# Row halves for two heads' score matmuls, the maxima's rows first in each half, and the maxima's split on GpSimd

## The chip, the cores and the metric

One Trainium2 chip, all 8 of its cores (two dies of four). Each core works on two of the 16 batch elements and nothing is exchanged between cores. The time is the device time of the slowest core, in microseconds; three runs of the kernel before gave 796.87 to 799.58 us, median 797.9.

## The reference

Four small transformer layers one after the other, on x of 16 x 256 x 128 (float32) with a context of 16 x 1601 x 128. Every attention has 16 heads of 8 dimensions. They are five attention jobs per batch element (`p` in the code) and a linear attention at the end:

```
L0: x = LN(x + mha(x, x))            # p=0, self
    x = LN(x + mha(x, ctx))          # p=1, cross, 1601 keys
    x = LN(x + relu(x@w1+b1)@w2+b2)
L1: x = x + attend(LN(x), causal)    # p=2, self, causal
    x = x + attend(LN(x), ctx)       # p=3, cross
    x = x + ffn(LN(x))
L2: x = LN(x + attend(x, ctx, mask)) # p=4, cross, masked, with an additive mask term
L3: x = LN(x + linear_attention(x, ctx))
```

In each attention the softmax is exp(score - row maximum), divided by its sum.

## The kernel before, in words

**Precision by parts.** Queries and keys are split into three bf16 parts each. Six products of parts are wanted, so a head of 8 dimensions takes 48 contraction rows (`HEAD_ROWS`, line 54): the keys' parts in the order `K_PART`, the queries' in the order `Q_PART`. The tile `kx` (128 partitions, 8 pairs of heads, keys) holds the even head of a pair in rows 0 to 47 and the odd one in rows 48 to 95. The tile `qx` (128, 16 heads, 256 queries) has one column block per head; the rows of the other head of the pair stay zero in it. Rows 96 to 98 (`MAX_ROW`, line 55) hold the negated row maxima in three bf16 parts, against ones in `kx`; rows 99 to 101 (`MASK_ROW`) hold ones in `qx` against the mask's parts in `kx`. The rest is zero. So one matmul over 128 rows gives scores minus maxima.

**The steps of an attention job** (names of tasks in the plan). Query projection `qproj` and split `qsplit` (VectorE, lines 1372 to 1383); store to DRAM `qstore` and spread into `qx` `qspread` (SyncE, lines 941 to 957); for keys `kproj`, `ksplit` (GpSimd for cross jobs, VectorE for self), `kstore`, `kspread` (GpSimd's queue for cross, lines 1527 to 1542). Then per quad of four heads:

- `mx`, `mxt`: maxima pass. TensorE computes raw scores with queries on the output's partitions, two fills of the three-bank ring `work` per task, one per head of the pair (line 1073; 512 columns each for cross jobs); VectorE reduces each bank to maxima (lines 1338, 1344, 1347). `mxt` does the last 65 keys. A cross quad has 12 `mx` and one `mxt`.
- `nm`: VectorE reduces the partial maxima (line 1356) and splits the result into three bf16 parts with four operations of 128x8 (lines 1364 to 1371).
- `mt`: TensorE transposes the parts onto partitions 96 to 98 of two ring banks (line 1103), ScalarE casts them into `qx` (line 1209).
- `st`: TensorE computes scores minus maxima with keys on the output's partitions, both heads of a pair in one matmul of 512 columns, two key tiles per step (line 1004), ScalarE takes the exponential of the 1024 columns (line 1189). Causal jobs add a mask by an identity matmul (lines 1008 and 1090).
- `pv`: value matmuls, four heads in four column strips of 32 (line 1025), float32. `qc` copies the sums out.

After the four quads come sums, output projection, norm and feed-forward in small dependent steps.

**Order.** `make_plan` (from line 320) is a list scheduler over estimated costs (`stages`, from line 148) and priorities (`URGENCY`). It yields one list, `PLAN`, and every engine runs its share of it in that order, waiting on semaphores. GpSimd's share holds the setup, cross `ksplit`, `kstore`, `kspread` (with a wait for the last score matmul of the cross job before), the mask's parts `amask`, the norms' powers and `phik1`. A quad's maxima may be prepared up to two quads ahead (`quad_slot`).

**Clearing.** In the setup VectorE zeroes `qx` of batch 0 and GpSimd that of batch 1, and SyncE's task `clear` copies constants into rows 96 to 127 of `kx` and rows 99 to 101 of `qx`. Only masked jobs use all 128 rows in the maxima pass, so only they need rows 96 to 98 of `qx` zero: VectorE clears them (line 1383).

## Time and profile before

| | |
|---|---|
| median of 3 runs (lowest, highest) | 797.9 us (796.87, 799.58) |
| span of the profiled execution, slowest core | 797.5 us |
| spans of the 8 cores | 789.4 to 797.5 us |
| mean granted TensorE clock, slowest core | 0.906 |
| TensorE busy | 674.8 us (85%) |
| VectorE busy | 562.6 us (71%) |
| ScalarE busy | 457.2 us (57%) |
| GpSimd busy | 132.2 us (17%) |

The profile is of one execution, on its slowest core; the profiled execution's own time is its span, 797.5 us. PE is TensorE's matmuls, PEld its weight loads, DVE VectorE, ACT ScalarE, POOL GpSimd, SP SyncE. Busy time of PE comes from pipelined matmuls whose ends are modelled. The granted clock is a share of 2.4 GHz.

### The profile page before, as it was taken

The numbers are of one execution on the slowest core, as the hardware profiler recorded it, in microseconds if no ns is written. First come the engines' busy times: TensorE is split into PE (matmuls) and PEld (weight loads), VectorE is DVE, ScalarE is ACT, GpSimd is POOL, SyncE is SP. The second block draws the span as 40 slices with busy tenths as digits, with TensorE's granted clock in tenths as the row PEclk, the third lists the DMA queues.
The fourth block names the chain that finished last, engine by engine and source line by source line (L and its number), as shares of the span: only waits on it lengthen the run. The fifth ranks groups of instructions, "written<-read, shape, count | busy, mean of one in ns | idle before, by whom it ended". The sixth has DMA issues, their size and how long they took to land.

```text
span 797.5 us, 13987 instructions; the slowest of 8 cores (789.4 to 797.5 us)
## 1 busy us (share of the span) xinstructions
PE 674.8 (85%) x5356; PEld 299.3 (38%) x5356; DVE 562.6 (71%) x1138; ACT 457.2 (57%) x599; POOL 132.2 (17%) x182
## 2 busy tenths in 40 slices
PE   4575657999999999927799989999999899998982
PEld 2333322333354354323354433543335334332321
DVE  4532849888878977216876888868887887889804
ACT  3253420687776666811276747766776576765780
POOL 4423420032013300000000350107000220000000
PEclk8877866899999999976599999999999999999995
DMA  6899760503071600080220150643109120000000
GB/s 154 194 160 194 159 123 0 192 5 124 2 120 46 199 5 2 20 145 0 60 62 1 53 154 1 105 128 101 44 17 154 42 41 1 1 2 7 2 1 7
DMA packets 36103, 56.40 MB, mean 71 GB/s; under 512 B 2248, under 2 KB 29482, under 8 KB 35908
## 3 DMA queue, kind: packets, MB, share of 16 engines
q0 software_dynamic: 5280, 29.69, 18.3%
q1 hardware_dynamic: 30470, 24.89, 12.4%
q10 hardware_dynamic: 288, 0.95, 0.4%
q8 instruction: 42, 0.69, 0.4%
q14 instruction: 23, 0.19, 0.1%
HBM read 33.02 MB, written 20.54 MB: 67 GB/s over the span
## 4 chain that ended last, share of the span: by engine, by line
PE 44%; DVE 13%; ACT 4%; issue 3%; DMA 3%; POOL 0%; DVEq 0%; POOLq 0%; SPq 0%; ACTq 0%
PE out_bank L1025 13%; PE score L1004 12%; PE work L1073 11%; DVE part_max L1344 6%; DMA qx<-q_parts 2%; ACT probs L1189 2%; ACT qx L1209 2%; PE work L1090 1%; PE score L1008 1%; PE work L1137 1%; PE work L1144 1%; PE work L1055 1%; PE work L1103 1%; PE work L1131 1%; PE work L1110 1%
## 5 line engine op out<-in xcount | busy, mean ns | idle before, releaser
L1344 DVE TENSOR_REDUCE part_max<-work 128x1 f32<-128x512 f32 x576 | 367.0, 684 | 91.1 <-PE work L1073 88.2
L1189 ACT ACTIVATE probs<-score 128x1024 f32<-128x1024 f32 (+1 forms) x344 | 338.5, 1022 | 137.7 <-PE score L1004 120.3
L1073 PE MATMUL work<-kx,qx 96*128 96x512 bf16 (+4 forms) x896 | 233.0, 347 | 49.7 <-DMA qx<-q_parts 17.9
L1004 PE MATMUL score<-qx,kx 128*128 128x512 bf16 (+1 forms) x688 | 203.6, 394 | 5.6 <-ACT qx L1209 3.6
L1025 PE MATMUL out_bank<-probs,vx 128*9 128x256 f32 (+1 forms) x2752 | 188.8, 386 | 1.3 <-ACT probs L1189 1.1
L1073 PEld LDWEIGHTS work<-kx,qx 96*128 96x128 bf16 (+1 forms) x896 | 71.4, 101 | 183.0 <-issue 71.1
L1025 PEld LDWEIGHTS out_bank<-probs,vx 128*9 128x9 f32 (+1 forms) x2752 | 60.4, 90 | 101.3 <-issue 59.4
L1004 PEld LDWEIGHTS score<-qx,kx 128*128 128x128 bf16 (+1 forms) x688 | 64.4, 102 | 81.7 <-issue 14.7
L1209 ACT CAST qx<-work 3x512 bf16<-3x512 f32 x80 | 46.3, 578 | 51.1 <-PE work L1103 45.6
L1347 DVE TENSOR_REDUCE neg_max<-work 128x2 f32<-128x512 f32 x64 | 41.1, 686 | 39.2 <-PE work L1073 32.0
L1568 POOL TENSOR_SCALAR var_eps<-mean_var 128x2 f32<-128x2 f32 x16 | 3.6, 223 | 389.9 <-DVE mean_var L1435 389.9
L1103 PE MATMUL work<-ident_bf,max_part 128*3 128x128 bf16 x320 | 29.2, 237 | 14.5 <-DVE max_part L1371 12.2
L1103 PEld LDWEIGHTS work<-ident_bf,max_part 128*3 128x3 bf16 x320 | 20.4, 90 | 32.6 <-issue 20.8
L858 POOL TENSOR_TENSOR k_full<-k_full,k_part 128x400 f32<-128x400 f32 (+1 forms) x24 | 22.7, 945 | 59.1 <-ACT k_part L1257 59.0
L1537 POOL DMA_DIRECT2D kx<-k_parts x12 | 7.8, 656 | 130.0 <-PE score L1004 112.5
L1406 DVE RECIPROCAL recip<-work 128x16 f32<-128x16 f32 x20 | 5.1, 254 | 30.9 <-PE work L1110 30.4
L1203 ACT COPY quad_out<-out_bank 128x256 f32<-128x256 f32 x32 | 11.9, 373 | 22.1 <-PE out_bank L1025 20.1
L860 POOL TENSOR_TENSOR k_part<-k_full,k_part 128x400 bf16<-128x400 f32 (+1 forms) x24 | 22.0, 917 | 0.7
L1338 DVE TENSOR_REDUCE part_max<-work 128x4 f32<-128x260 f32 x48 | 18.3, 423 | 4.0 <-PE work L1073 2.1
L1266 ACT COPY x_t<-work 128x256 f32<-128x256 f32 x8 | 3.0, 374 | 30.7 <-PE work L1131 30.5
L1050 PE MATMUL work<-ctx_n,w_next 128*128 128x400 f32 (+1 forms) x16 | 11.1, 815 | 8.2 <-DMA ctx_n<-in_ctxT_dram 8.2
L1266 ACT COPY yt<-work 128x256 f32<-128x256 f32 x6 | 2.3, 376 | 26.3 <-PE work L1131 26.3
(135 smaller groups left out, 515.1 us busy)
## 6 DMA issues: line engine op xcount, KB each, us to landing
kx<-k_parts POOLq DMA_DIRECT2D x12, 1200.8 KB, 16.1
k_parts<-k_part POOLq DMA_DIRECT2D x6, 1200.8 KB, 7.5
k_parts<-k_part POOLq DMA_DIRECT2D x6, 800.5 KB, 6.6
ctx_n<-in_ctxT_dram SPq DMA_DIRECT2D x5, 800.5 KB, 8.4
qx<-q_parts SPq DMA_DIRECT2D x20, 192.0 KB, 4.0
k_parts<-k_part POOLq DMA_DIRECT2D x6, 400.2 KB, 5.9
q_parts<-q_part SPq DMA_DIRECT2D x10, 192.0 KB, 3.0
w_rest<-in_w_rest_dram SPq DMA_DIRECT2D x2, 930.0 KB, 8.5
```

The lines of the kernel that those rows point to most:

```text
L858: ops.tensor_tensor(f, f, part[:, 0, :], ALU.subtract).then_inc(split.sem, 1)
L860: ops.tensor_tensor(part[:, 2, :], f, part[:, 1, :], ALU.subtract).then_inc(split.sem, 1)
L1004: last = nc.tensor.matmul(score[n % 2][0:m, x, :, :], kx[k, j.b][:, pr, 128 * tl:128 * tl + m], qx[j.b][:, 2 * pr:2 * pr + 2, :], start=Tr ...
L1025: last = nc.tensor.matmul(out_bank[HEAD_SUMS * h4:HEAD_SUMS * h4 + VW, :], vx[k, j.b][0:m, tl, 4 * quad + h4, :], probs[0:m, slot, pair if ...
L1073: return nc.tensor.matmul(o_, qx[j.b][0:rows, h, 128 * i:128 * i + 128], kx[k, j.b][0:rows, h // 2, at:at + n], start=True, stop=j.p != CA ...
L1103: last = nc.tensor.matmul(banks[x][MAX_ROW:MAX_ROW + 3, at:at + 128], max_part[:, slot, i, 2 * x + a, :], ident_bf[:], start=True, stop=Tr ...
L1189: nc.scalar.activation(probs[0:m, n % PROB_SLOTS, :, :, :], score[n % 2][0:m], ACT.Exp).then_inc(probs_ready.sem, 1)
L1203: nc.scalar.copy(sums[:, quad, :], out_bank[:]).then_inc(quad_copied.sem, 1)
L1209: nc.scalar.copy(qx[j.b][MAX_ROW:MAX_ROW + 3, h:h + 2, :], work[ring.bank(fill)][MAX_ROW:MAX_ROW + 3, :].rearrange("p (h n) -> p h n", h=2 ...
L1338: nc.vector.tensor_reduce(part_max[:, slot, a::2, :, MCHUNKS], s[:, 0:2 * QT * MTAIL].rearrange("q (p i n) -> q p i n", p=2, i=QT), AX_X, ...
L1344: nc.vector.tensor_reduce(part_max[:, slot, h4, i, c:c + 1], s[:], AX_X, ALU.max).then_inc(free, 1)
L1347: nc.vector.tensor_reduce(neg_max[:, slot, :, h4:h4 + 1], s[:].rearrange("q (i n) -> q i n", i=QT), AX_X, ALU.max, negate=True).then_inc(f ...
```

## The change

Each head of a pair gets a half of the array's rows of its own (`HALF = 64`). In each half rows 0 to 2 hold the maxima's parts, rows 3 to 5 the mask's rows (`PART_ROWS = 6`), and rows 6 to 53 the head's 48 rows (`ALL_ROWS = 54`). `qx` shrinks to one column block per pair (128, 8, 256), as no rows of another head must be zero. A maxima task issues one matmul of 512 columns per half; a score step issues four of 256 columns, alternating between the halves, each half with its own bank. All jobs use all 54 rows in the maxima pass, so every job but the first of a batch element needs the maxima's rows zero; GpSimd clears them with two memsets in its share of `qspread`. The transposes of a quad's maxima go to partitions 0 and 64 of a single bank. The four splitting operations move from VectorE to GpSimd; VectorE keeps the reduction of the partial maxima for cross jobs. The causal mask is added first, with one identity matmul of 512 columns per bank. The planner's costs follow, so the order of the tasks changes too.

```diff
-MAX_ROW = 2 * HEAD_ROWS
-MASK_ROW = MAX_ROW + 3
+HALF = 64
+PART_ROWS = 6
+ALL_ROWS = PART_ROWS + HEAD_ROWS
@@ work_fills
-    if t[0] in ("mx", "mxt", "mt"):
+    if t[0] in ("mx", "mxt"):
         return [t + (0,), t + (1,)]
@@ stages
     if name == "qsplit":
-        return [("dve", 3.2 if masked(j) else 1.2)]
+        return [("dve", 1.8)]
     if name == "mx":
-        return [("pe", 0.86 if j.p == CAUSAL else 0.43), ("dve", 1.2)]
+        return [("pe", 0.7 if j.p == CAUSAL else 0.26), ("dve", 1.28)]
     if name == "mxt":
-        return [("pe", 0.22), ("dve", 0.68)]
+        return [("pe", 0.15), ("dve", 0.78)]
     if name == "nm":
-        return [("dve", 1.12)]
+        return [("dve", 0.25 if cross else 0.02), ("pool", 1.7)]
     if name == "mt":
-        return [("pe", 0.5), ("act", 1.0)]
+        return [("pe", 0.5), ("act", 1.2)]
     if name == "st":
-        return [("pe", 0.9 if j.p == CAUSAL else 0.44), ("act", 0.92)]
+        return [("pe", 0.7 if j.p == CAUSAL else 0.28), ("act", 0.99)]
@@ sync, clear
-                    sp.dma_start(kx[k, j.b][MAX_ROW:128, :, :], rest_bf[:, 0:KEYS[k]].unsqueeze(1).to_broadcast([128 - MAX_ROW, NPAIR, KEYS[k]]))
+                    for a in range(2):
+                        sp.dma_start(kx[k, j.b][HALF * a:HALF * a + PART_ROWS, :, :],
+                                     const_bf[3:9, 0:KEYS[k]].unsqueeze(1).to_broadcast([PART_ROWS, NPAIR, KEYS[k]])).then_inc(keys_set[k][j.b], 16)
+                        if k == SELF:
+                            sp.dma_start(qx[j.b][HALF * a:HALF * a + PART_ROWS, :, :],
+                                         const_bf[0:6, 0:SQ].unsqueeze(1).to_broadcast([PART_ROWS, NPAIR, SQ])).then_inc(queries_set[j.b], 16)
@@ tensor, st
+                    if j.p == CAUSAL:
+                        for a in range(2):
+                            nc.tensor.matmul(score[n % 2][:, a, :, :], ident_bf[:], causal_k[:], start=True, stop=False)
...
-                        last = nc.tensor.matmul(score[n % 2][0:m, x, :, :], kx[k, j.b][:, pr, 128 * tl:128 * tl + m],
-                                                qx[j.b][:, 2 * pr:2 * pr + 2, :], start=True, stop=j.p != CAUSAL)
+                        for a in range(2):
+                            half = slice(HALF * a, HALF * a + ALL_ROWS)
+                            last = nc.tensor.matmul(score[n % 2][0:m, a, x, :], kx[k, j.b][half, pr, 128 * tl:128 * tl + m], qx[j.b][half, pr, :],
+                                                    start=j.p != CAUSAL, stop=j.p != CAUSAL or x == 1, tile_position=(HALF * a, 0))
@@ tensor, mx: wait before a job's first
-                            if masked(j):
-                                pe.wait_ge(max_cleared.sem, max_cleared.at(j))
+                            if j.p:
+                                pe.wait_ge(max_cleared[j.b].sem, max_cleared[j.b].at((j, 1)))
+                    def max_scores(o_, pair, a, i, at, n, stop=True):
+                        half = slice(HALF * a, HALF * a + ALL_ROWS)
+                        return nc.tensor.matmul(o_, qx[j.b][half, pair, 128 * i:128 * i + 128], kx[k, j.b][half, pair, at:at + n],
+                                                start=j.p != CAUSAL, stop=stop, tile_position=(HALF * a, 0))
@@ scalar, mt
+                    ring.wait_ready(act, fill)
+                    for a in range(2):
+                        nc.scalar.copy(qx[j.b][HALF * a:HALF * a + 3, 2 * quad:2 * quad + 2, :], 
+                                       bank[HALF * a:HALF * a + 3, :].rearrange("p (h n) -> p h n", h=2)).then_inc(max_placed.sem, 1)
@@ gpsimd
-            step(nc.gpsimd.memset(qx[1][:].rearrange("p h n -> p (h n)").bitcast(F32), 0.0))
+                elif name == "qspread" and j.p:
+                    wait_last_use(pool, before(j))
+                    pool.wait_ge(*own)
+                    for a in range(2):
+                        nc.gpsimd.memset(qx[b][HALF * a:HALF * a + 3, :, :].rearrange("p h n -> p (h n)").bitcast(F32), 0.0)\
+                            .then_inc(max_cleared[b].sem, 1)
+                elif name == "nm":
...
+                    nc.gpsimd.tensor_copy(part[0], whole).then_inc(max_split.sem, 1)
+                    nc.gpsimd.tensor_tensor(rest, whole, part[0], ALU.subtract).then_inc(max_split.sem, 1)
+                    nc.gpsimd.tensor_copy(part[1], rest).then_inc(max_split.sem, 1)
+                    nc.gpsimd.tensor_tensor(part[2], rest, part[1], ALU.subtract).then_inc(max_split.sem, 1)
```

Left out are waits (ahead of the split: for the reduction, and for the casts into `qx` of the quad two before; between its operations), index changes and the setup of the constants.

## Rows read from the trace of the kernel before

**Rows 1.** The page: busy us of each engine (share of the span) xinstructions.

```profile
PE 674.8 (85%) x5356; PEld 299.3 (38%) x5356; DVE 562.6 (71%) x1138; ACT 457.2 (57%) x599; POOL 132.2 (17%) x182
```

**Rows 2.** Busy us of each engine (xinstructions), granted clock, DMA share, GB/s, by stretch.

```profile
0.00:117.00 117.00, 65.45 (x371) 34.07 (x372) 55.35 (x107) 40.94 (x68) 45.02 (x64) 0.77 0.82 168
117.00:140.00 23.00, 18.70 (x70) 5.93 (x69) 20.24 (x42) 2.83 (x5) 0.95 (x2) 0.65 0.00 0
140.00:300.00 160.00, 155.06 (x1286) 68.03 (x1286) 132.53 (x268) 113.81 (x148) 27.39 (x38) 0.97 0.33 87
300.00:340.00 40.00, 37.27 (x364) 16.19 (x364) 18.44 (x43) 29.99 (x40) 2.30 (x4) 1.00 0.04 11
340.00:400.00 60.00, 35.60 (x146) 17.28 (x148) 33.26 (x79) 11.00 (x22) 2.80 (x6) 0.63 0.36 68
400.00:760.00 360.00, 342.57 (x2951) 149.72 (x2943) 294.66 (x574) 241.94 (x298) 51.87 (x64) 0.99 0.22 51
760.00:780.00 20.00, 16.89 (x173) 5.87 (x172) 1.10 (x4) 15.53 (x19) 0.00 (x0) 1.00 0.00 1
...
```

**Rows 3.** Chain of 335 to 402, longest piece: start us, us, what.

```profile
...
340.27 18.75 DMA qx<-q_parts
...
```

**Rows 4.** Timeline, one period: start us, us, engine, line, operation [idle before <-releaser].

```profile
...
667.07 1.05 PE L1025 MATMUL out_bank<-probs,vx 128*9 128x256 f32 x16
...
668.05 0.61 PE L1073 MATMUL work<-kx,qx 128*128 128x512 bf16 x2
...
668.48 2.58 DVE L1344 TENSOR_REDUCE part_max<-work 128x1 f32<-128x512 f32 x4 [0.23 <-PE work L1073]
668.50 1.03 PE L1004 MATMUL score<-qx,kx 128*128 128x512 bf16 x4
669.13 1.94 ACT L1189 ACTIVATE probs<-score 128x1024 f32<-128x1024 f32 x2 [0.88 <-PE score L1004]
...
669.36 0.60 PE L1073 MATMUL work<-kx,qx 128*128 128x512 bf16 x2
...
669.88 1.05 PE L1025 MATMUL out_bank<-probs,vx 128*9 128x256 f32 x16
...
```

**Rows 5.** The page, the value matmuls: xcount | busy us, mean ns | idle.

```profile
L1025 PE MATMUL out_bank<-probs,vx 128*9 128x256 f32 (+1 forms) x2752 | 188.8, 386 | 1.3 <-ACT probs L1189 1.1
```

**Rows 6.** Instructions on the maxima's parts: xcount, ns min/median/max.

```profile
...
L1364 DVE CAST max_part<-neg_max x40: 167/179/2991, 36.1 to 758.7; 128x8 bf16<-128x8 f32 x40
L1366 DVE TENSOR_TENSOR max_rest<-neg_max,max_part x40: 166/167/820, 36.3 to 759.0; 128x8 f32<-128x8 f32 x40
L1369 DVE CAST max_part<-max_rest x40: 178/180/830, 36.6 to 759.3; 128x8 bf16<-128x8 f32 x40
L1371 DVE TENSOR_TENSOR max_part<-max_rest,max_part x40: 172/173/1499, 36.8 to 759.5; 128x8 bf16<-128x8 f32 x40
...
```

**Rows 7.** Groups of GpSimd: xcount | busy us, mean ns | idle <-releasers.

```profile
...
L1571 POOL TENSOR_TENSOR rstd<-var_eps,half_neg 128x2 f32<-128x2 f32 x16 | 11.5, 717 | 1.3
...
L1537 POOL DMA_DIRECT2D kx<-k_parts x12 | 7.8, 656 | 130.0 <-PE score L1004 112.5 <-DMA k_parts<-k_part 17.5
...
L1498 POOL MEMSET qx<- 128x2048 f32 x1 | 1.8, 1805 | 0.3 <-POOLq L1640 0.3
...
```

**Rows 8.** Timeline of 96 to 124, GpSimd and VectorE at once.

```profile
...
101.14 3.08 POOL L1560 TENSOR_TENSOR k_part<-k_full,k_part 2x1601 bf16<-2x1601 f32 x1
101.26 2.99 DVE L1364 CAST max_part<-neg_max 128x8 bf16<-128x8 f32 x1
...
```

**Rows 9.** Transfers by line: xcount, KB each, median us to landing.

```profile
...
kx<-hid SPq DMA_DIRECT2D x2, 800.5 KB, 26.4
...
```

**Rows 10.** First splitting operation (L1364) of 400 to 760: us, busy (xcount).

```profile
...
400.00:760.00 360.00, 3.87 (x19) 0.99 0.22 51
...
```

**Rows 11.** By stretch, 4 us each, where the clock falls.

```profile
716.00:720.00 4.00, 2.46 (x23) 1.15 (x15) 3.66 (x13) 0.37 (x1) 0.06 (x1) 1.00 0.01 4
720.00:724.00 4.00, 2.05 (x11) 0.79 (x11) 3.58 (x12) 1.12 (x2) 0.87 (x2) 0.81 0.00 0
```

More of the change, by code:

```diff
@@ L154, in stages @@
     if name == "clear":
-        return [("sp", DMA_ISSUE), ("dma", 5.0 if cross else DMA_LATENCY)]
+        return [("sp", 2 * DMA_ISSUE), ("dma", 5.0 if cross else DMA_LATENCY)]
     if name == "load_ctx":
@@ L735, in build @@
         k_spread = {k: [Signal(sem(f"k_spread{k}{b}"), [(j, n) for j in key_jobs[k] if j.b == b
-                                                        for n in range(3 if masked(j) else 2)], 16)
+                                                        for n in range(4 if masked(j) else 2)], 16)
                         for b in range(B)] for k in KEYS}
-        max_cleared = Signal(sem("max_cleared"), [j for j in query_jobs if masked(j)])
         quads = [a[1:] for a in tasks("nm")]
@@ L741, in build @@
         max_split = Signal(sem("max_split"), [q + (n,) for q in quads for n in range(4)])
+        max_cleared = [Signal(sem(f"max_cleared{b}"), [(j, a) for j in query_jobs if j.b == b and j.p for a in range(2)]) for b in range(B)]
         max_placed = Signal(sem("max_placed"), [a[1:] + (n,) for a in tasks("mt") for n in range(2)])
@@ L1098, in _ @@
                     for x in range(2):
-                        ring.wait_free(pe, fills[x])
-                        for a in range(2):
-                            for i in range(QT):
-                                at = (a * QT + i) * 128
-                                last = nc.tensor.matmul(banks[x][MAX_ROW:MAX_ROW + 3, at:at + 128], max_part[:, slot, i, 2 * x + a, :], ident_bf[:],
-                                                        start=True, stop=True, tile_position=(0, MAX_ROW))
-                        last.then_inc(full[x], 1)
+                        for i in range(QT):
+                            for a in range(2):
+                                at = (x * QT + i) * 128
+                                last = nc.tensor.matmul(banks[0][HALF * a:HALF * a + 3, at:at + 128], max_part[:, slot, i, 2 * x + a, :], ident_bf[:],
+                                                        start=True, stop=True, tile_position=(0, HALF * a))
+                    last.then_inc(full[0], 1)
                 elif name[:3] == "tsu":
@@ L1205, in _ @@
                     quad = task[2]
-                    for x, fill in enumerate(fills):
-                        ring.wait_ready(act, fill)
-                        h = 4 * quad + 2 * x
-                        nc.scalar.copy(qx[j.b][MAX_ROW:MAX_ROW + 3, h:h + 2, :],
-                                       work[ring.bank(fill)][MAX_ROW:MAX_ROW + 3, :].rearrange("p (h n) -> p h n", h=2)).then_inc(max_placed.sem, 1)
-                        act.wait_ge(max_placed.sem, max_placed.at((j, quad, x)))
-                        act.sem_inc(ring.free[ring.bank(fill)], 1)
+                    ring.wait_ready(act, fill)
+                    for a in range(2):
+                        nc.scalar.copy(qx[j.b][HALF * a:HALF * a + 3, 2 * quad:2 * quad + 2, :],
+                                       bank[HALF * a:HALF * a + 3, :].rearrange("p (h n) -> p h n", h=2)).then_inc(max_placed.sem, 1)
+                    act.wait_ge(max_placed.sem, max_placed.at((j, quad, 1)))
+                    act.sem_inc(free, 1)
                 elif name == "vproj" and j.p not in bv:
@@ L1520, in _ @@
             assert done[0] == N_SETUP_POOL, done[0]
+            own = (setup_pool, N_SETUP_POOL)
             for task in PLAN:
@@ L1561, in _ @@
                     wait_apart(pool, amask_made, N_AMASK)
+                    own = (amask_made, N_AMASK)
                     nc.gpsimd.dma_start(amask_d, amask_part).then_inc(amask_stored, 16)
+                elif name == "nm":
+                    quad = task[2]
+                    slot, old = quad_slot(j, quad)
+                    if k == CROSS:
+                        pool.wait_ge(max_ready.sem, max_ready.at((j, quad)))
+                    else:
+                        wait_quad_maxima(pool, j, quad)
+                    if old is not None:
+                        pool.wait_ge(max_placed.sem, max_placed.at(old + (1,)))
+                    whole, rest = neg_max[:, slot], max_rest[:, slot]
+                    part = [max_part[:, slot, :, :, c] for c in range(3)]
+                    apart(pool)
+                    nc.gpsimd.tensor_copy(part[0], whole).then_inc(max_split.sem, 1)
+                    pool.wait_ge(max_split.sem, max_split.at((j, quad, 0)))
+                    nc.gpsimd.tensor_tensor(rest, whole, part[0], ALU.subtract).then_inc(max_split.sem, 1)
+                    pool.wait_ge(max_split.sem, max_split.at((j, quad, 1)))
+                    apart(pool)
+                    nc.gpsimd.tensor_copy(part[1], rest).then_inc(max_split.sem, 1)
+                    pool.wait_ge(max_split.sem, max_split.at((j, quad, 2)))
+                    nc.gpsimd.tensor_tensor(part[2], rest, part[1], ALU.subtract).then_inc(max_split.sem, 1)
+                    own = (max_split.sem, max_split.at((j, quad, 3)))
                 elif name[:2] == "ln":
```

115 lines of the change are left out of this document (44 added, 71 removed).

## The prediction

> **What bounds the kernel now.** I read the busy totals first, then a table by stretch, then one period of a full stretch, and last the groups and waits of the engines that the change loads or relieves. The totals [rows 1] show TensorE at 674.8 of 797.5 us and VectorE second at 562.6; averages hide that the bound changes by stretch. In the table by stretch [rows 2], 140 to 300, 300 to 340 and 400 to 760 (560 us, 70% of the span) are TensorE's: it is busy 155.06 of 160, 37.27 of 40 and 342.57 of 360 us, at a granted clock of 0.97 to 1.00 (the 2.4 GHz level), while VectorE is busy 132.53, 18.44 and 294.66 us. From 0 to 117 no engine is full and the DMA share is 0.82: this is the start, bound by transfers. From 117 to 140 VectorE is full (20.24 of 23). From 340 to 400 a transfer holds everything for 18.75 us [rows 3], then VectorE and a chain of small steps follow. From 760 to 780 only ScalarE (15.53) and TensorE (16.89) work; the last 18 us are one chain.
>
> One period of a full stretch is in [rows 4]. From one block of value matmuls (16, at 667.07) to the next (669.88) are 2.81 us. TensorE issues 16 value matmuls, 2 maxima matmuls, 4 score matmuls, 2 maxima matmuls: 0.98 + 0.45 + 0.86 + 0.52 us by the starts. VectorE does 4 reductions in 2.58 us and idles 0.23 us for TensorE; ScalarE does 2 exponentials in 1.94 us and idles 0.88 us. So TensorE is the bound by a thin margin: VectorE would be full at 2.58.
>
> **The score and maxima matmuls.** A 512-column matmul costs 0.86/4 = 0.215 us there. The change replaces two such maxima matmuls by two of 512 columns in the two row halves, and two score matmuls by four of 256 columns. If the halves overlap fully, a maxima pair takes 0.215 us instead of 0.43 and four score matmuls 0.215 instead of 0.43. The trace shows no matmul placed in row halves. The bounds are full overlap (0.215) and none (0.43, with more for the added weight loads should those not hide). The nearest row is the value block: 16 matmuls in four column strips, busy 1.05 us together [rows 4], against a mean of 386 ns for one [rows 5]; 16 x 0.386 is 6.2 us, so strips do run beside each other here. I take 0.26, near the overlap end. TensorE's period becomes 0.98 + 0.10 (the gap ahead of the value block, 0.52 - 0.43) + 4 x 0.26 = 2.12 us, below VectorE's 2.58. The causal job's identity matmuls (512 columns each, once per bank instead of two of 256) stay whole-array work, so it gains only on its score part.
>
> A whole-array matmul followed by the four-strip block costs that 0.1 us gap in [rows 4]. The Trainium skill, TensorEngine Tiling (Array Packing), section Key Properties, says that changing the tiling mode drains TensorE, not only changing tiles. By that rule each side of the causal identity matmuls, and of a projection placed between score matmuls, now pays a drain that it did not pay before. Priced with the 0.1 us gap, two hundred such changes would be 20 us of TensorE time, hidden while VectorE is the bound and paid where TensorE or a chain is; by the rule the time of the second rival below would be some 10 us later, 763.
>
> **VectorE.** The four small operations that split a quad's maxima go to GpSimd: 40 times 167 + 180 + 179 + 173 ns, 0.70 us undisturbed, with maxima up to 2.99 us [rows 6]. I take 0.75 us per quad outside the start. The reductions out of PSUM stay: 2.58/4 = 0.645 us each, nothing of them changes. The two cleared rows of masked jobs leave VectorE as well (two memsets), and of the two whole-tile memsets in the setup one was GpSimd's (1.8 us [rows 7]).
>
> **GpSimd.** It is busy 132.2 of 797.5 us. Its nearest small operation, 128x2, takes 717 ns [rows 7]. Four operations on 128x8 are therefore bounded at 0.7 us (VectorE's price) and 2.9 us (4 x 717) plus hops; I take 1.7. The maxima of a quad are prepared one quad ahead (two slots), and a quad takes about 15.5 us of reductions, so 1 us more between the last reduction and the transposes is hidden; without that lead it would cost 1 us x 40. Behind a waiting instruction GpSimd's queue stands still: it waited 112.5 us for the last score matmul of the job before and 17.5 us for stored keys ahead of the keys' spread [rows 7]. Splits written behind such a wait come late; those ahead do not, and the order is by expected time. The memsets of the maxima's rows (2 per job after the first, 3 x 1024 elements, at most 1.8 us each by the 128x2048 row) run beside the queries' store and spread, and come before the first maxima matmul; at nothing while that is so, at up to 3.6 us x 8 if they come after. Sharing with VectorE: a cast of 128x8 on VectorE took 2.99 us (median 0.18) while GpSimd's 3.08 us subtraction ran [rows 6, 8]. The Trainium skill, SBUF — State Buffer, section Who interferes with whom, says that a VectorE copy or cast in a two-port mode and a GpSimd operation exclude each other for a whole instruction. The trace agrees in that row (2.99 against 3.08 us); by the rule the moved casts no longer stall VectorE, which is worth up to 3 us at the start and is in none of the terms.
>
> **ScalarE.** Two casts of 3x512 per quad before and after; one bank of the ring is filled per quad instead of two. Price zero, bounds 0 and 0.2 us x 40: the first cast now waits for four more transposes of 128 columns, 4 x 0.215/4.
>
> **Start.** The two transfers that fill the unused rows of the cross keys move 800.5 KB each and land after 26.4 us [rows 9]; with 12 rows instead of 32 they move 300 KB each. One MB less in a stretch that moves 168 GB/s [rows 2] is at most 6 us; the least is 0, if other transfers set the end. I take 3. SyncE issues two more small transfers per clearing, off the path.
>
> **The sum.** Once VectorE is the bound, what share can it hold? In 117 to 140 it held 0.88 alone; now 0.83 and 0.82 beside TensorE's bound; in the period, 2.58 of 2.81 is 0.92. In-order queues and three shared banks cost something: I take 0.90, with ends 0.82 (no better than now) and 0.95.
> 140 to 300: 11 quads (the same view) x 0.75 = 8.3 less, (132.5 - 8.3)/0.90 = 138, a gain of 22.
> 400 to 760: 19 quads by the count of the first splitting operation [rows 10], 14.3 less, (294.7 - 14.3)/0.90 = 311.5, a gain of 48.5.
> 300 to 340: VectorE is not the bound; ScalarE's 29.99 us at 0.93 give 32.3, a gain of 7.7 (TensorE's 37.27, with 1.72 of each 2.81 us falling to 1.04, come to 28 and fit below).
> 760 to 780: ScalarE bound, a gain of 0.5.
> 0 to 140: a gain of 3. 340 to 400 and the tail: 0, their chains do not change.
> Together 81.7. Against it I set 5 us for TensorE's clock: it fell in four places in the full stretches, one of them 716 to 724, where TensorE was busy 2.46 of 4 us at 1.00 and the next 4 us were granted 0.81 [rows 11]; with more idle time in TensorE I let it fall about as often again, each time costing about 1.2 us (a period at the 1.2 GHz level, 2 x 2.12 less overheads, less the 2.7 it has). That gives 797.5 - 81.7 + 5 = 721 us. The span is 0.4 us below the median of the runs (797.9), so the same number stands for the median.
>
> **Rivals.**
> *The halves do not overlap.* Then TensorE stays the bound and the time is about 797.5, or up to 817 if added weight loads leave one more gap of 0.1 us in each of the 560/2.81 = 199 periods. Against it: the strips of the value block. The point from which it decides: TensorE's period passes VectorE's when a pair takes more than (2.6 - 1.08)/4 = 0.38 us.
> *The chains show.* With TensorE faster, the fixed chains between jobs (sums, projection, norm, query split, store, spread) are covered by less other work, in-order queues block each other, and VectorE holds only 0.84: 147.9 + 333.8 in place of 138 + 311.5, so 753. For it: the hole of 340 to 360 [rows 3], and VectorE's 0.82 now. Late splits behind a waiting GpSimd come under this too, each adding a few us.
> *TensorE's clock falls through the full stretches* (slower side). TensorE would be busy 2.12 of 2.7 us where it is now never idle; it was granted the full level through the stretches where it was full and lost it after places like 716 to 720 [rows 11]. Whether the new mix is full enough the rows don't tell. A period at the 1.2 GHz level takes about 3.9 us (twice the 1.94 that stream at best), 1.2 more than at the high level. There are about (138 + 311)/2.7 = 166 periods; from 64 of them at the low level the gain is gone, and at half of them the time is 721 + 100 = 820. Against it: a TensorE that is full at the low level regained the high one, since the stretch that 716 to 724 lies in has 0.99 as its mean [rows 2].
>
> **How the numbers follow.** The forecast (VectorE bound, share 0.87 to 0.95) has 0.60, with 700 to 738; the chains 0.24; no overlap 0.07; the clock 0.05; something else, such as queues standing behind GpSimd, 0.04. The range that leaves out the last cases: 693 to 768. About 0.3% (2.4 us) is what a measurement tells from no change. Faster: 0.60 + 0.24 and a little of the rest, 0.86. Same 0.05 and slower 0.09 come from no overlap and the clock.
>
> **What would show it.** Starts of the two maxima matmuls of a pair a few ns apart, and four score matmuls within about 0.25 us; a period of 2.6 to 2.7 us with VectorE's idle time under 0.15; TensorE's busy share near 0.8 and VectorE's near 0.72 of the span; no small VectorE operation on the maxima's parts; ScalarE's share in 300 to 340 above 0.9. Wrong would be: pair starts 0.2 us apart; waits of TensorE for the split or for the cleared rows of more than some 10 us in all; a granted clock below 0.9 in the full stretches.

## The result and the profile after

The changed kernel takes 807.67 us (804.94 to 808.75) against 797.38 us (796.44 to 799.58) for the kernel before in the same session: ratio 1.0118, 95% interval 1.0096 to 1.0139. The chip sometimes runs a program in a slower state; ratios here and below leave such runs out, medians are of all runs, so the two can differ by up to 1%. The changed kernel is slower; the forecast was 721 us, range 693 to 768. The profiled execution has a span of 805.2 us.

The page of the changed kernel, busy us of each engine, answers to [rows 1]:

```profile
PE 640.3 (80%) x5980; PEld 272.0 (34%) x5980; DVE 509.0 (63%) x976; ACT 450.7 (56%) x599; POOL 178.5 (22%) x359
...
L1340 DVE TENSOR_REDUCE part_max<-work 128x1 f32<-128x512 f32 x576 | 361.9, 682 | 141.9 <-PE work L1072 138.0
...
```

TensorE is busy 34.5 us less and VectorE 53.6 us less, and still the span grew by 7.7 us. VectorE comes out near the forecast (0.72 of 721 us are 519), TensorE far above it (0.8 of 721 us are 577), in part because a matmul counts for longer where the granted clock is low. VectorE's reductions now wait 138.0 us in all for a maxima matmul.

The same table by stretch as [rows 2], of the changed kernel (busy us and xinstructions of PE, PEld, DVE, ACT, POOL; granted clock; DMA share; GB/s):

```profile
0.00:117.00 117.00, 62.52 (x422) 30.97 (x422) 39.22 (x75) 42.64 (x71) 52.23 (x97) 0.70 0.77 158
...
140.00:300.00 160.00, 140.69 (x1319) 56.84 (x1319) 115.95 (x217) 103.03 (x136) 36.41 (x72) 0.84 0.37 87
300.00:340.00 40.00, 38.33 (x434) 15.21 (x434) 20.46 (x40) 31.54 (x41) 3.44 (x17) 0.97 0.01 2
340.00:400.00 60.00, 30.32 (x183) 14.68 (x175) 22.20 (x55) 11.85 (x21) 6.75 (x11) 0.64 0.38 54
400.00:760.00 360.00, 322.46 (x3269) 137.72 (x3268) 276.34 (x512) 237.53 (x302) 75.44 (x150) 0.89 0.25 55
...
```

In the full stretches VectorE holds 115.95/160 = 0.72 and 276.34/360 = 0.77, where the forecast set 0.90, and the granted clock is 0.84 and 0.89 instead of 0.97 and 0.99. No engine is full.

The longest transfers on the chain of waits of the changed kernel (start us, us, what), which answer to [rows 3], and under them the queues and issues of 346 to 370 (queue: packets, MB, share; issue: count, KB each, median us to landing):

```profile
93.80 24.20 DMA qx<-q_parts
...
347.86 22.13 DMA q_parts<-q_part
370.68 4.12 DMA qx<-q_parts
...
q0 software_dynamic: 416, 2.46, 74.7%
q1 hardware_dynamic: 816, 0.39, 11.5%
...
kx<-k_parts POOLq DMA_DIRECT2D x2, 1200.8 KB, 18.2
...
q_parts<-q_part SPq DMA_DIRECT2D x1, 128.0 KB, 21.7
...
```

A 128 KB transfer of queries takes 21.7 us while GpSimd's queue moves 2.4 MB of the next job's keys. Near 340 us the kernel before had such a wait too, for the queries' spread ([rows 3]: 18.75 us). The one at 94 us is not in its chain in that size: TensorE waited 3.7 us for the queries there. Last, the timeline of the changed kernel after a quad's end (start us, us, engine, line, operation, [idle before it <- what ended it]):

```profile
204.31 7.27 DVE L1340 TENSOR_REDUCE part_max<-work 128x1 f32<-128x512 f32 x12 [0.16 <-PE work L1072]
204.35 0.19 POOL L1564 CAST max_part<-neg_max 128x8 bf16<-128x8 f32 x1 [10.75 <-DVE neg_max L1350]
...
206.85 0.39 PE L1072 MATMUL work<-kx,qx 54*128 54x512 bf16 x1 [0.21 <-DVE part_max L1340]
...
210.52 1.90 PE L1022 MATMUL out_bank<-probs,vx 128*9 128x256 f32 x16
...
212.99 3.76 DVE L1340 TENSOR_REDUCE part_max<-work 128x1 f32<-128x512 f32 x6 [1.41 <-PE work L1072]
...
214.06 1.05 PE L1022 MATMUL out_bank<-probs,vx 128*9 128x256 f32 x16
...
215.80 1.05 PE L1022 MATMUL out_bank<-probs,vx 128*9 128x256 f32 x16
...
218.49 1.05 PE L1022 MATMUL out_bank<-probs,vx 128*9 128x256 f32 x16
...
```

VectorE has twelve reductions one after the other and TensorE waits for it. Then the clock falls (0.78 granted from 208 to 212) and a value block takes 1.90 us instead of the 1.05 of [rows 4]. From that block to the next are 3.54 us, and VectorE stands 1.41 us of them for TensorE; from 215.80 to 218.49, with the same work and the full clock, are 2.69 us. So a fall of the clock costs 0.85 us here.

### The profile page after: what moved, and what is told of

It reads as the page before. It is cut to its first block, busy times and chain, and to the rows that moved or that the text cites. A ratio compares the mean times of both kernels' runs of the same rounds, so it can differ in the third digit from the quotient of the medians.

```text
span 805.2 us, 15227 instructions; the slowest of 8 cores (795.5 to 805.2 us)
## 1 busy us (share of the span) xinstructions
PE 640.3 (80%) x5980; PEld 272.0 (34%) x5980; DVE 509.0 (63%) x976; ACT 450.7 (56%) x599; POOL 178.5 (22%) x359
## 4 chain that ended last, share of the span: by engine, by line
PE 54%; DVE 16%; DMA 14%; ACT 8%; issue 5%; SPq 1%; POOL 1%; ACTq 0%; POOLq 0%; DVEq 0%
PE out_bank L1022 19%; PE work L1072 11%; DVE part_max L1340 11%; PE score L1004 9%; DMA q_parts<-q_part 5%; DMA qx<-q_parts 4%; ACT probs L1186 3%; DMA k_parts<-k_part 3%; PE work L1052 2%; PE work L1047 2%; ACT qx L1205 2%; PE work L1086 2%; DMA ctx_n<-in_ctx_dram 1%; PE work L1148 1%; PE work L1141 1%
## 5 line engine op out<-in xcount | busy, mean ns | idle before, releaser
L1340 DVE TENSOR_REDUCE part_max<-work 128x1 f32<-128x512 f32 x576 | 361.9, 682 | 141.9 <-PE work L1072 138.0
L1186 ACT ACTIVATE probs<-score 128x1024 f32<-128x1024 f32 (+1 forms) x344 | 333.8, 1023 | 89.0 <-PE score L1004 82.1
L1072 PE MATMUL work<-kx,qx 54*128 54x512 bf16 (+2 forms) x896 | 210.3, 371 | 77.4 <-DMA qx<-q_parts 45.2
L1022 PE MATMUL out_bank<-probs,vx 128*9 128x256 f32 (+1 forms) x2752 | 202.7, 410 | 11.3 <-ACT probs L1186 6.7
L1004 PE MATMUL score<-qx,kx 54*128 54x256 bf16 (+1 forms) x1376 | 143.0, 297 | 10.3 <-ACT probs L1186 6.4
L1072 PEld LDWEIGHTS work<-kx,qx 54*128 54x128 bf16 x896 | 55.5, 97 | 230.0 <-DVE part_max L1340 76.6
L1004 PEld LDWEIGHTS score<-qx,kx 54*128 54x128 bf16 (+1 forms) x1376 | 64.6, 102 | 71.1 <-ACT probs L1186 30.1
L1564 POOL CAST max_part<-neg_max 128x8 bf16<-128x8 f32 x40 | 7.9, 197 | 312.5 <-DVE neg_max L1350 243.4
L861 POOL TENSOR_TENSOR k_full<-k_full,k_part 128x400 f32<-128x400 f32 (+1 forms) x24 | 22.8, 952 | 28.0 <-ACT k_part L1253 27.7
L1100 PE MATMUL work<-ident_bf,max_part 128*3 128x128 bf16 x320 | 17.9, 241 | 6.5 <-DVE part_max L1340 4.3
L1047 PE MATMUL work<-ctx_n,w_rest 128*128 128x400 f32 (+1 forms) x32 | 16.6, 602 | 2.5 <-DVE part_max L1340 2.1
```

What stands on the lines that cost most here:

```text
L861: ops.tensor_tensor(f, f, part[:, 0, :], ALU.subtract).then_inc(split.sem, 1)
L1004: last = nc.tensor.matmul(score[n % 2][0:m, a, x, :], kx[k, j.b][half, pr, 128 * tl:128 * tl + m], qx[j.b][half, pr, :], start=j.p != CAUS ...
L1022: last = nc.tensor.matmul(out_bank[HEAD_SUMS * h4:HEAD_SUMS * h4 + VW, :], vx[k, j.b][0:m, tl, 4 * quad + h4, :], probs[0:m, slot, a, pair ...
L1047: nc.tensor.matmul(banks[0][:, 0:n], wk[j.p], src[:, at:at + n], start=True, stop=True).then_inc(full[0], 1)
L1072: return nc.tensor.matmul(o_, qx[j.b][half, pair, 128 * i:128 * i + 128], kx[k, j.b][half, pair, at:at + n], start=j.p != CAUSAL, stop=sto ...
L1100: last = nc.tensor.matmul(banks[0][HALF * a:HALF * a + 3, at:at + 128], max_part[:, slot, i, 2 * x + a, :], ident_bf[:], start=True, stop= ...
```

## The experiments

Each ran against the kernel before on the same chip; a ratio is to it (798.94, 798.25, 797.99 and 798.07 us in the four sets), with its 95% interval. "List" is the order of all tasks that the planner writes from its table of expected costs, `stages`. The change edits that table too, so it changes the list. The forecast had not priced that. How far two lists differ is told below by the number of their 1361 tasks that stand more than ten places apart.

**The list undone, roughly.** The table of before in the changed kernel; the maxima's transposes still count as one fill, so the list is not quite that of before.

```
-        return [("pe", 0.7 if j.p == CAUSAL else 0.26), ("dve", 1.28)]
+        return [("pe", 0.86 if j.p == CAUSAL else 0.43), ("dve", 1.2)]
...
```

> The changed kernel with the planner's costs of the kernel before, so close to the old order of tasks (maxima and score tasks spaced for 0.43 us of TensorE each). Theory CLOCK (TensorE, faster per task, loses its high level in the full stretches, 0.89 granted in 400 to 760 against 0.99, and the low level then holds everybody): the order changes little in how full TensorE is, the mean clock stays 0.81 to 0.86 and the time 790 to 812. Theory ORDER (the new costs gave a list in which bursts of maxima tasks and transfers leave holes, as the 24 us wait for queries at 94 us and the 22 us at 348 us): the time falls to 740 to 775 and the holes of 94 and 348 shrink to before's. Theory SPLIT (GpSimd's split comes late): no change, 800 to 815.

787.21 us, 0.9841 (0.9813 to 0.9869). From slower to faster by the order alone. It is less than ORDER expected (740 to 775) and a little more than CLOCK did (790 to 812).

**TensorE's work of the cross maxima doubled.**

```
-                            last = max_scores(banks[a][:], pair, a, i, MCHUNK * c, MCHUNK)
+                            for _ in range(2):
+                                last = max_scores(banks[a][:], pair, a, i, MCHUNK * c, MCHUNK)
```

> The changed kernel, same order, with each 512-column maxima matmul of the cross jobs issued twice into its bank (the second overwrites the first with the same values), 576 more matmuls of 0.215 us in halves: only added work for TensorE. CLOCK: TensorE stays full, the clock rises from 0.83 to 0.87 or more and the time does not rise, or falls to 780 to 800, although up to 120 us of TensorE work (576 x 0.215 with no overlap) are added. ORDER and SPLIT: the clock may rise but the time rises by part of the added work where TensorE is the last, to 810 to 850.

832.9 us, 1.0426 (1.0368 to 1.0483), 25 us above the changed kernel, at a clock of 0.86 to 0.88 where that has 0.82 to 0.84. The added work is 288 pairs of some 0.23 us, 66 us; so 40 us of it did not show. Idle time of TensorE can have taken them in, or the higher clock can have given them back; this run does not tell the two apart.

**The split on GpSimd alone,** in the kernel before with its own list.

> The kernel before, same order, with only the four splitting operations of a quad's maxima moved from VectorE to GpSimd. SPLIT: later transposes, 803 to 815. CLOCK and ORDER: 36 us of VectorE work off an engine that is not the bound, small delays behind GpSimd's waits: 792 to 800, clock 0.90 to 0.91.

785.19 us, 0.9829 (0.9805 to 0.9853), better than any theory expected. Taking four small steps per quad from VectorE, 160 in all, is worth 14 us, although TensorE was busy for 96% of the full stretches [rows 2]. Which of VectorE's waits that shortened is not shown.

**The new table under the kernel before.** The transposes of a quad still count as two fills there, and this matters: the list that comes out differs from the changed kernel's in 499 tasks, while the changed kernel's differs from the old one in only 82.

> The kernel before with the planner's costs of the changed one: the old matmuls and the old split in an order made for the new ones. ORDER: 820 to 860, with holes where the changed kernel has them (queries at 94 and 348 us). CLOCK: TensorE is full as before, clock 0.89 to 0.91, and the time 798 to 815.

850.14 us, 1.0627 (1.0593 to 1.0661): 51 us lost with no instruction changed. So an edit of the table can cost that much. What the changed kernel's own list would cost the kernel before was not run.

**The change with exactly the list of before,** and the same with the split back on VectorE (halves only). Both have the old table, and this beside it:

```
+def plan_fills(t):
+    return [t + (0,), t + (1,)] if t[0] == "mt" else work_fills(t)
...
```

> The changed kernel with exactly the task list of the kernel before (1361 tasks, the transposes counted as two fills in planning): the new mapping and GpSimd's split without any change of order. ORDER: like the run with the old costs, 780 to 790, 1 to 2% under the kernel before. CLOCK: the halves give nothing beyond the split alone (785), since each us that TensorE saves in the full stretches is idle time that lowers its clock: 783 to 792, clock 0.84 to 0.87. If the clock did not matter, TensorE's 1.72 us of 2.81 per period falling to about 1 should give 735 to 755.

> The same list and the new mapping, but the split back on VectorE: the halves alone. If the effects add (split -1.7%), 797 to 805, no gain from the halves. If split and halves need each other (VectorE the bound once TensorE is fast), 790 to 800.

781.53 us, 0.9805 (0.9743 to 0.9867), and 789.02 us, 0.9892 (0.9874 to 0.991). So at the old list the split alone is worth 1.7%, the halves alone 1.1%, both 2.0%; the changed kernel's list takes 26 us (3.2% by the ratios) back. The interval of the first run is 10 us wide. Its time lies in the range of ORDER (780 to 790), and its granted clock of 0.845 to 0.864 in that of CLOCK (0.84 to 0.87), 1.5 us below CLOCK's range of times, so this run does not decide between them. What it contradicts is that the clock does not matter (735 to 755). The halves alone are a little better than both of their ranges (790 to 800 and 797 to 805).

The timeline of the change with the old list, in a stretch at the full clock, against [rows 4]:

```profile
670.94 7.50 DVE L1345 TENSOR_REDUCE part_max<-work 128x1 f32<-128x512 f32 x12
...
673.27 1.05 PE L1027 MATMUL out_bank<-probs,vx 128*9 128x256 f32 x16
674.25 0.39 PE L1077 MATMUL work<-kx,qx 54*128 54x512 bf16 x2
674.48 0.60 PE L1009 MATMUL score<-qx,kx 54*128 54x256 bf16 x8
674.90 1.94 ACT L1191 ACTIVATE probs<-score 128x1024 f32<-128x1024 f32 x2 [0.54 <-PE score L1009]
674.92 0.90 PE L1077 MATMUL work<-kx,qx 54*128 54x512 bf16 x2
675.75 1.05 PE L1027 MATMUL out_bank<-probs,vx 128*9 128x256 f32 x16
...
```

By the starts a maxima pair takes 0.23 us and eight 256-column score matmuls 0.44, so the halves overlap fully. The period is 2.48 us where it was 2.81, and VectorE does its twelve reductions without a gap. The mechanism of the forecast is there. But of the 37 periods with just this work that this trace shows whole, only 25 take 2.47 or 2.48 us; the other 12, each partly at the low level of the clock, take 3.10 to 3.75 us, and the mean is 2.80.

**TensorE's slack,** on the change with the old list: one more 256-column maxima matmul in the first half ahead of each of 288 cross pairs, 31 us of work.

```
+                            if a == 0:
+                                max_scores(banks[a][:, 0:256], pair, a, i, MCHUNK * c, 256)
                             last = max_scores(banks[a][:], pair, a, i, MCHUNK * c, MCHUNK)
```

> As e7_exact_order, and in every cross maxima task one added matmul of 256 columns in the first half, into the bank that is then overwritten: 288 x 0.107 = 31 us of added TensorE time at the high level. CLOCK: the clock rises by 0.01 to 0.03 and the time stays within 3 us of e7 or falls. If idle time of TensorE is not what costs, the time rises by 8 to 20 us.

782.99 us, 0.9809 (0.9781 to 0.9836), 1.5 us more than without it, which is within the noise. CLOCK had expected this (within 3 us, clock up by 0.01 to 0.03), the other theory 8 to 20 us more. The added work is not simply slack, though: with it the period at the full clock is 2.58 us instead of 2.48 (675.91 to 678.49, and in 28 of 34 periods of this kind). In return only 5 of the 34 take over 3 us, the mean is 2.75, and the granted clock is 0.859 to 0.874 instead of 0.845 to 0.864. So TensorE is close to the bound even with the halves, and fewer falls of the clock pay back what the added work costs.

**Which entries of the table:** the new table, but TensorE's terms of maxima and scores as before.

> The changed kernel with its own costs, but TensorE's terms of maxima and score tasks as before (0.43, 0.22, 0.44). ORDER by TensorE's too small costs (a list that lets maxima tasks run in bursts because they seem cheap): 785 to 795. If the harm comes from the other entries (GpSimd's 1.7 us for the split, VectorE's 1.28): 800 to 812.

796.37 us, 0.9977 (0.9955 to 0.9999): 11 of the 26 us, just outside the ranges of both theories (785 to 795 and 800 to 812). The other entries carry the rest. Nothing here says that shorter terms are wrong as such; the planner knows no contention between transfers and no order other than its own.

**The queries' transfer ahead of the keys'.** The chain names the queries' transfer; the suspect is the 2.4 MB that GpSimd's queue sends for a job that starts some 100 us later. The issues of both in the changed kernel (start us, us, queue or engine):

```profile
346.28 1.99 SPq L832 DMA_DIRECT2D q_parts<-q_part  x3
...
346.49 1.35 POOL L1514 DMA_DIRECT2D kx<-k_parts  x2 [5.73 <-PE score L1004]
```

They are 0.2 us apart. Four kernels hold the keys back until the queries have landed, by a later place in the list and by a wait: the change with the old list, the changed kernel, the kernel before, and the kernel before with the split on GpSimd.

```
+for p in (1, 3):
+    PLAN.remove(("kspread", Job(p, 1)))
+    PLAN.insert(PLAN.index(("qspread", Job(p, 0))) + 1, ("kspread", Job(p, 1)))
...
                     wait_apart(pool, k_stored[k].sem, k_stored[k].at(j))
+                    if j.b and not masked(j):
+                        wait_apart(pool, q_spread[0].sem, q_spread[0].at(Job(j.p, 0)))
```

> The change with the order of before, and the two big transfers that spread the next cross job's keys (2.4 MB in all, GpSimd's queue, issued 1.8 us from the queries' own store or spread) held until the queries of the running job have landed. Without it: 781.5 us, with 22.8 us at 90 and 21.1 us at 332 in which the chain is the queries' transfer. TRANSFER: the queries' small transfer (192 KB) waits in the shared DMA engines behind the keys' one; alone it takes about 2 to 4 us (3.9 and 2.1 us elsewhere in the trace), so each hole shrinks by 15 to 18 us and the time is 781.5 - 30 = 752, range 748 to 765 (the keys are wanted only some 100 us later). RIVAL: the hole is time that something else would take anyway (GpSimd's mask work of 16 us, VectorE's backlog of reductions behind it): then the time is 775 to 783.

> The changed kernel with its own order and the same hold on the keys' two transfers. Without it: 807.7 us, with 24.2 us at 94 and 22.1 + 4.1 us at 348 on the queries' transfers. TRANSFER: 807.7 - 33 = 775, range 770 to 788. RIVAL as above: 800 to 810. If it gains clearly more than the run with the order of before does (by over 5 us), the holes are a part of what the new order costs; if it gains the same, the order's 26 us lie elsewhere.

> The kernel before with the same hold. Without it: 798 us, with 18.75 us at 340 on the queries' transfer and no such entry at 94 that long. TRANSFER: 14 us less at 340 and some at 94, so 776 to 786. RIVAL: 793 to 799.

> The kernel before with the split on GpSimd (785.2 us) and the same hold. TRANSFER: 762 to 772. RIVAL: 781 to 786. Against the first run of this set it shows what the two row halves are worth once the holes are gone: HALVES MATTER MORE THEN says the first is faster by over 10 us; TENSORE'S LOW LEVEL SETS IT says within 5 us, as now (3.7).

747.67 us, 0.9355 (0.9307 to 0.9402); 770.44 us, 0.9648 (0.962 to 0.9676); 772.39 us, 0.9679 (0.966 to 0.9697); 762.11 us, 0.955 (0.9522 to 0.9578). That is a gain of 34, 37, 26 and 23 us. Of the transfer theory's ranges two are met, the second and the fourth; the first is missed by 0.3 us and the third by 3.6, both to the faster side. Issues of 308 to 340 in the first of them, the columns as above:

```profile
kx<-k_parts POOLq DMA_DIRECT2D x2, 1200.8 KB, 17.2
...
q_parts<-q_part SPq DMA_DIRECT2D x1, 128.0 KB, 1.8
...
```

The same 128 KB land in 1.8 us instead of 21.7. Two readings follow. The new list costs 22.8 us still (770.4 against 747.7), so the holes are only some 3 of its 26. And the two row halves, worth 3.7 us on top of the split with the holes (785.2 to 781.5), are worth 14.4 without them (762.1 to 747.7; by the ratios 2 and 16): most of what they save had been handed to a wait. The intervals of the two kernels with halves are some 10 and 8 us wide, so how large a part it is stays uncertain. That the gain is over 10 us is what HALVES MATTER MORE THEN expected. The first of the four is 6.5% faster than the kernel before and, by the two ratios (0.9355/1.0118), 7.5% faster than the changed one.

**Where the list's 23 us sit.** One list up to the end of the first cross job (some 235 us), the other behind it, the queries ahead in both.

```
+LEAD, REST_OF = make_plan_new(), make_plan()
+LEAD = LEAD[:LEAD.index(("qc", Job(1, 0), 3)) + 1]
+PLAN = LEAD + [t for t in REST_OF if t not in LEAD]
```

> The change, queries' transfer ahead of the keys', with the changed kernel's own order up to the end of the first cross job (the last copy of its outputs, at some 235 us) and the order of before for all that is left. By the times at which quads end in the two pure runs, the new order is 6 us behind at that point (237.75 against 231.81), so LOCAL says 747.7 + 6 = 754, range 749 to 758. SPREAD (the harm is a little everywhere, or the sum isn't one of parts) says 757 to 765.

> The reverse: order of before up to that task, the new order behind it. LOCAL: the pure runs differ by 15.6 us more in the next stretch alone (quads that end at 259.74 and 288.64 against 263.64 and 308.22, where TensorE stands for 8 us in front of the first causal maxima, whose keys have not landed), and by 26 at the end, so 747.7 + 17 = 765, range 760 to 770, and the two runs' losses add up to about 23. SPREAD: 755 to 760.

752.16 us, 0.9435 (0.9393 to 0.9477), and 774.87 us, 0.9633 (0.9584 to 0.9682), whose ratio stands for 769. By the ratios that is 6 us above the best kernel for the first part and 22 for the second, each uncertain by some 5 us, and 28 together against 23 in one piece: within these errors the harm adds up by parts, and most lies behind the first cross job. Both runs are in the ranges of LOCAL. The chain of waits of the changed kernel with the queries ahead shows the largest piece, then its table by stretch there:

```profile
258.05 6.54 DMA q_parts<-q_part
...
266.00 3.31 DMA k_parts<-k_part
...
269.98 4.31 DMA kx<-k_parts
...
270.00:280.00 10.00, 5.61 (x21) 1.65 (x21) 2.79 (x5) 1.62 (x3) 0.24 (x2) 0.50 0.19 39
```

The new list puts the causal job's first maxima at a place where its keys have not landed; TensorE's queue is in order, so everything behind stands with it, at the low clock level after. The quad that ends there takes 264 to 308, with the old list 260 to 289. The 6 us before this place and the 7 behind it I have not traced.

**TensorE's slack once more,** the added 31 us on the best kernel.

> The best kernel so far (747.7 us) with one more 256-column maxima matmul in the first row half ahead of each of the 288 cross maxima pairs: 288 x 0.107 = 31 us of work more for TensorE at the high level, outputs unchanged. SLACK: TensorE has room, nothing changes, 746 to 750. BOUND AT THE LOW LEVEL: 77.7 us of TensorE's busy time in the full stretches are at the low level, where the added matmul costs 0.21 us and TensorE's blocks are on the chain of waits, so 755 to 765. CLOCK: added work keeps the granted clock up (over 0.90 instead of 0.87) and the time falls to 735 to 745.

752.64 us, 0.9418 (0.9385 to 0.9452): 5 us more for 31 us of work, at a clock of 0.877 to 0.898 where the best kernel has 0.868 to 0.885. None of the three theories: their ranges are 746 to 750, 755 to 765 and 735 to 745. Again the period at the full clock is 2.58 us instead of 2.48. The expectation's 77.7 us at the low level are counted from 222 us to the end; in the full stretches (140 to 300 and 370 to 710) they are 45.

## Why the prediction was wrong

**Order of the work: the step that failed first.** The forecast took the list as given and never priced the edits of the planner's table; it speaks of "the order is by expected time" without asking what new expected times do to it. The new list costs the changed kernel 26 us. That alone turns a gain of 2.0% into a loss of 1.2%.

**VectorE's share of 0.90: the step that was mis-sized.** At the old list the change gains 17 us, not 77. Two tables by stretch show why, each row cut at the copies that end quads: the kernel before, then the best kernel (old list, queries ahead), the same four quads in each.

```profile
486.54:505.78 19.24, 18.92 (x171) 7.23 (x172) 16.65 (x32) 14.18 (x17) 1.89 (x3) 1.00 0.03 6
505.78:534.64 28.86, 28.26 (x239) 15.35 (x239) 20.65 (x47) 19.61 (x30) 0.94 (x2) 1.00 0.74 150
597.28:631.27 33.99, 30.02 (x238) 15.73 (x239) 24.93 (x48) 21.32 (x31) 5.37 (x3) 0.95 0.62 103
...
716.50:744.30 27.80, 24.03 (x197) 9.19 (x198) 24.48 (x56) 15.22 (x18) 0.94 (x2) 0.94 0.02 6
```

```profile
443.49:460.58 17.09, 15.80 (x198) 6.18 (x200) 15.52 (x28) 14.18 (x17) 2.18 (x7) 1.00 0.05 17
460.58:489.70 29.12, 25.81 (x265) 14.06 (x265) 19.85 (x44) 19.63 (x29) 2.84 (x8) 1.00 0.89 154
548.60:583.93 35.33, 26.63 (x265) 14.27 (x265) 22.68 (x48) 21.00 (x31) 9.13 (x11) 0.91 0.72 104
...
664.54:692.13 27.59, 22.08 (x224) 8.40 (x226) 23.36 (x49) 15.21 (x19) 2.53 (x10) 0.81 0.02 6
```

A quad with nothing but scores and maxima falls from 19.24 to 17.09 us, and VectorE holds 15.52/17.09 = 0.91: the forecast's term, met. A quad that carries another job's end and projections takes 29 to 35 us before and after, though TensorE is busy 2 to 3.4 us less in it. There VectorE was never near full (20.65 of 28.86); TensorE was (28.26), and what it lost became waiting. In the quad from 460.58 the chain of waits goes through projections, copies and feed-forward on TensorE, ScalarE and VectorE in pieces of 0.4 to 1.4 us. In the one from 548.60 its longest pieces are a transfer and the GpSimd step that waits for it:

```profile
559.60 14.27 DMA ctx_n<-in_ctx_dram
...
574.10 4.41 POOL phi L1601
```

What of this sets each such quad was not tested by a run. The forecast had 0.75 us less per quad about right and divided a whole stretch by 0.90, as if its quads were alike; [rows 2] hides that, and cuts at the ends of quads would have shown it in the trace of before. The forecast's rival "the chains show" had the direction, with 753 us for a share of 0.84; measured were 0.72 and 0.77.

**TensorE's clock: the rival given 0.05, and a term of 5 us that was too small.** It came about as to the clock: 0.84 and 0.89 in the full stretches, below the 0.9 that the forecast named as the mark of being wrong. The place it named is right too (TensorE idle a little in each period, the level falls after a wait, as at 208). The price of one fall was about right: the forecast has 1.2 us, and the slowest periods take 3.75 us where the others take 2.48. The number of falls was not. As the full level is 1 and the low one 0.5, a granted 0.84 of 160 us and 0.89 of 360 us mean 130 us at the low level in these stretches, and 17 us before (0.97 and 0.99). By the 3.54 us against 2.69 shown above, the 113 us more would be worth some 27 us. That is an estimate, as not every place at the low level is so full. No run isolates it: what raised the clock added work to TensorE too, and the time did not fall (783.0 against 781.5 us, 752.6 against 747.7, 832.9 against 807.7). Part of this price is also in the 26 us of the list, as the old list has fewer low stretches (0.86 granted over the span against 0.83).

**Transfers: costed at nothing, and that hid the gain.** The forecast kept the 340 to 400 stretch at a gain of 0 and the start at 3. The hole near 340 stayed, 22.13 and 4.12 us at 348 where [rows 3] had 18.75, and one of 24.20 us came up at 94. The forecast read [rows 3] as "a transfer holds everything" and did not ask what shared the DMA engines with it.

**Right.** The pair of maxima matmuls (0.26 us taken, 0.23 measured). VectorE's work: 53.6 us less, 509 us busy. The split on GpSimd, with less than the 1.7 us a quad taken:

```profile
L1564 POOL CAST max_part<-neg_max x40: 188/198/208, 32.0 to 767.4; 128x8 bf16<-128x8 f32 x40
L1566 POOL TENSOR_TENSOR max_rest<-neg_max,max_part x40: 194/199/489, 32.2 to 767.7; 128x8 f32<-128x8 f32 x40
L1569 POOL CAST max_part<-max_rest x40: 192/198/225, 32.6 to 768.1; 128x8 bf16<-128x8 f32 x40
L1571 POOL TENSOR_TENSOR max_part<-max_rest,max_part x40: 208/209/387, 32.9 to 768.4; 128x8 bf16<-128x8 f32 x40
```

Four operations of 0.2 us (count, ns min/median/max in the changed kernel), 1.15 us with the gaps between them, and TensorE waits 1.8 us for them in all. The nearest row that I had, 717 ns for 128x2 [rows 7], was no guide. The stalls of 3 us of [rows 6] are gone with them.

**The causal job got dearer on TensorE.** The timeline of the best kernel, causal maxima:

```profile
258.35 0.39 PE L1094 MATMUL work<-causal_q,ident_bf 128*128 128x512 bf16 x1
258.67 0.39 PE L1080 MATMUL work<-kx,qx 54*128 54x256 bf16 x2
258.99 0.39 PE L1094 MATMUL work<-causal_q,ident_bf 128*128 128x512 bf16 x1
...
```

A bank takes 0.32 + 0.32 us. In the kernel before, the four 256-column matmuls of a bank start 0.11 us apart, 0.45 in all:

```profile
290.66 0.28 PE L1073 MATMUL work<-kx,qx 96*128 96x256 bf16 x1
290.77 0.27 PE L1090 MATMUL work<-causal_q,ident_bf 128*128 128x256 bf16 x1
...
```

So a switch between whole-array and half-array matmuls costs 0.32 - 0.215 = 0.11 us behind the 512 columns, and 0.21 behind the pair if that overlaps. The Trainium skill, TensorEngine Tiling (Array Packing), Key Properties, says that changing the mode drains TensorE. The trace agrees, if nothing else lies in these gaps, and puts 0.11 to 0.21 us on it. For 32 such banks of maxima that is 32 x 0.19 = 6 us, beside VectorE's reductions of 0.65 us a bank and so mostly hidden.

## What to carry to other kernels

When a planner orders the work by expected costs, an edit of its table is a change of its own: run the new mapping with exactly the old list before judging either, and compare the lists themselves, as the same table can give another list under another rule. Cut the table by stretch at the ends of units of work, not at round times; a mean share over unlike units can't be divided by. And when a small transfer tops the chain of waits, look at what else is in the DMA engines in that window: here one hold on a transfer that nobody needed yet was worth 3 to 4.6%, more than the change itself. Last, work added to an engine is a test of slack only if its clock stays the same: here the period grew by 0.10 us and fewer falls of the clock paid most of it back.

## What the runs showed of the hardware

A small transfer on SyncE's queue does not get its share by bytes beside a large one of GpSimd's. From 346 to 370 GpSimd's queue moved 2.46 MB in 416 packets (5.9 KB each) and SyncE's 0.39 MB in 816 (0.48 KB each), and the small one ended within some 2 us of the large one: 21.7 us for 128 KB, 1.8 us alone. The Trainium skill, DMA: Bandwidth & Descriptors, Queues, rings and completion order, says that a DMA engine goes round its queues packet by packet. By that rule a queue of small packets gets the fewer bytes. The trace agrees for most of the time: from 352 to 366 us SyncE's queue moved 255 packets and GpSimd's 287, which is 0.13 against 1.74 MB. From 348 to 352 it was 2 against 81, for which no run shows the reason; the first 399 packets of SyncE's had gone before 348, ahead of the keys.

GpSimd's operations on 128x8 take 198 to 209 ns, nearly as fast as VectorE's (167 to 180 ns, [rows 6]). Moving them cost little here: 1.15 us a quad with the gaps, and 1.8 us of TensorE's waiting in the whole run.

With half-array matmuls TensorE does the same work in fewer busy microseconds and its granted clock over the span falls. At the list of before and with the split on GpSimd it is 0.92 with whole-array matmuls and 0.86 with the halves; the changed kernel has 0.83. Of the kernels that send the queries first, the two with whole-array matmuls had 0.92 to 0.95, the best one with halves 0.87 to 0.89.
